# Filling a sorted-row buffer in DRAM from a constant in DRAM, earlier in the queue

### What is the reference?

```
x = x + L0_xattn(layernorm(x), ctx)      # channel attention
x = x + L0_ffn(layernorm(x))             # 32 experts, top 8 tokens each
x = x + L1_xattn(layernorm(x), ctx)      # rotary, 16 heads, window of 32
# L1_ffn(layernorm(x)):
logits = xf @ Wr.T + br
expert_idx = argmax(logits, axis=-1)
h = relu(einsum('td,efd->etf', xf, W1) + b1[:, None, :])
y = einsum('etf,edf->etd', h, W2) + b2[:, None, :]
x = x + y[expert_idx, arange(T)]
```

### What was edited?

The tile view `blank`, POOL's two instructions and the semaphore `blank_ready` go. A new input `blank` of 128 x 257 values in DRAM holds 128 ready rows; the fill copies it 65 times, DRAM to DRAM, each copy one contiguous run of 128 x 257 values. Fill and sorting constants stand right behind the last expert weights in the queue, ahead of the wait for `rot_done`. VectorE's wait for the fill ahead of `pick(0, 4)`, which overwrote the tile, goes; POOL's wait before the scatters stays.

```diff
-        blank = gates[:, 0:XW]
@@ sync
             for g in range(RING + 1, NG):
                 sp.wait_ge(o_done, g - RING + 1)
                 sp.dma_start(in_ring[slot_of(g)][:, 1], a["w2"][:, g]).then_inc(w2_in[g], 16)
+            sp.wait_ge(xn_ready, 2)
+            sp.dma_start(rows[:, 0:SORTS], a["sort"]).then_inc(sort_in, 16)
+            sp.dma_start(sorted_x.rearrange("(b p) d -> b (p d)", p=P),
+                         a["blank"].rearrange("p d -> (p d)").unsqueeze(0).broadcast_to([FREE_ROW // P + 1, P * XW])).then_inc(blank_stored, 16)
             sp.wait_ge(rot_done, 2 * HG)
             sp.dma_start(cx[:], a["fb2"]).then_inc(fb2_in, 16)
-            sp.wait_ge(xn_ready, 2)
-            sp.dma_start(rows[:, 0:SORTS], a["sort"]).then_inc(sort_in, 16)
-
-            sp.wait_ge(blank_ready, 2)
-            sp.dma_start(sorted_x.rearrange("(b p) d -> p b d", p=P), over(blank, FREE_ROW // P + 1)).then_inc(blank_stored, 16)
             sp.wait_ge(s1_ready, NT)
@@ gpsimd
             inverse_root(2)
-            pool.wait_ge(ffn0_ready, 1)
-            pool.wait_ge(sort_in, 16)
-            nc.gpsimd.memset(blank[:, 0:2 * D], 0.0).then_inc(blank_ready, 1)
-            nc.gpsimd.tensor_copy(blank[:, 2 * D:XW], rows[:, SORT_FREE:SORT_FREE + 1]).then_inc(blank_ready, 1)
@@ vector
                     route(0, 3, 1)
-                    dve.wait_ge(blank_stored, 16)
                     pick(0, 4)
@@ inputs
+    x["blank"] = con(np.zeros((P, 2 * D)), np.full((P, 1), T)).astype(np.float32)
```

More of the change, by code:

```diff
@@ L184, in build @@
         fb1_in, fb2_in, fw_in, sort_in = sem("fb1_in"), sem("fb2_in"), sem("fw_in"), sem("sort_in")
-        blank_ready, blank_stored, sorted_stored = sem("blank_ready"), sem("blank_stored"), sem("sorted_stored")
+        blank_stored, sorted_stored = sem("blank_stored"), sem("sorted_stored")
         xs_in = [sem(f"xs_in{b}") for b in range(NB)]
```

### Where does the old version spend its time?

The page is one execution under the profiler, slowest core; times in us unless marked ns, Lnnn a source line. Parts: engine busy times, 40 slices in busy tenths (PEclk is TensorE's granted clock), DMA queues, the critical chain, the costliest instruction groups (busy, mean ns, idle before and its releaser), DMA issues.

```text
span 229.7 us, 6968 instructions
## 1 busy us (share of the span) xinstructions
PE 174.0 (76%) x2847; PEld 119.6 (52%) x2847; DVE 156.3 (68%) x357; ACT 86.7 (38%) x145; POOL 96.1 (42%) x87
## 2 busy tenths in 40 slices
PE   0489785569999959878497688997988214999990
PEld 0453252132554533324145578886786103899990
DVE  1729998862664639599869998999854450666760
ACT  0865902015433225400105354544642011777740
POOL 6720063244322444099954444343105820055554
PEclk9999997557999999999979999999999755799998
DMA  6999999204772021999991000005930214441000
GB/s 224 396 429 417 424 412 421 98 0 138 255 263 83 1 80 37 303 291 312 283 274 37 6 3 3 6 3 191 428 123 26 102 59 115 117 137 32 20 21 7
DMA packets 15711, 37.77 MB, mean 164 GB/s; under 512 B 1328, under 2 KB 12082, under 8 KB 13376
## 3 DMA queue, kind: packets, MB, share of 16 engines
q1 hardware_dynamic: 14816, 35.75, 44.9%
q0 software_dynamic: 864, 1.58, 2.0%
HBM read 27.19 MB, written 10.59 MB: 164 GB/s over the span
## 4 chain that ended last, share of the span: by engine, by line
PE 41%; DVE 28%; issue 10%; POOL 9%; ACT 5%; DMA 4%; SPq 1%; POOLq 1%; DVEq 0%; ACTq 0%
PE ps L1100 7%; PE ps L1108 6%; PE ps L898 4%; PE ps L809 4%; PE ps L976 3%; PE ps L916 3%; DVE r L661 3%; DVE small L668 2%; DVE r L670 2%; POOL r L317 2%; POOL r L318 2%; DVE small L664 2%; DMA cols<-in_cols 2%; PE ps L908 2%; PE ps L1040 2%
## 5 line engine op out<-in xcount | busy, mean ns | idle before, releaser
L317 POOL TENSOR_TENSOR r<-r 128x512 f32<-128x512 f32 x13 | 16.5, 1273 | 46.5 <-DVE r L557 46.4
L376 POOL DMA_INDIRECT out<-r,token x15 | 14.7, 979 | 26.4 <-DVE token L769 24.9
L344 POOL TENSOR_TENSOR r<-r,small 128x1024 f32<-128x1024 f32 x8 | 15.3, 1918 | 14.2 <-DVE small L664 14.2
L461 ACT ACTIVATE r<-r 128x1024 f32<-128x1024 f32 x8 | 8.5, 1058 | 29.4 <-POOL r L344 29.4
L774 DVE TENSOR_TENSOR r<-ps,r 128x512 f32<-128x512 f32 x15 | 10.4, 692 | 12.2 <-PE ps L1100 6.7
L809 PE MATMUL ps<-xnT,wq 128*128 128x512 f32 x32 | 16.6, 650 | 2.4 <-DVE r L557 2.4
L976 PE MATMUL ps<-r 32*64 32x64 f32 x1024 | 14.7, 235 | 4.9 <-issue 3.9
L1100 PE MATMUL ps<-r 128*128 128x128 f32 x120 | 17.6, 296 | 0.9 <-ACT r L495 0.9
L556 DVE TENSOR_TENSOR r<-ps,con 128x1024 f32<-128x1024 f32 x13 | 15.8, 1218 | 3.2 <-PE ps L809 2.5
L809 PE MATMUL ps<-cxT,wk 128*128 128x512 f32 x32 | 17.3, 672 | 0.0
L976 PEld LDWEIGHTS ps<-r 32*64 32x64 f32 x1024 | 12.7, 134 | 8.7 <-issue 7.0
(11 more groups left out here) (176 smaller groups left out, 356.8 us busy)
## 6 DMA issues: line engine op xcount, KB each, us to landing
r<-in_w SPq DMA_DIRECT2D x16, 1024.0 KB, 12.2
sorted_x<-gates SPq DMA_DIRECT2D x1, 8352.5 KB, 31.9
r<-in_fw SPq DMA_DIRECT2D x2, 2048.0 KB, 11.1
r<-sorted_x SPq DMA_DIRECT2D x15, 128.5 KB, 2.1
x<-in_x SPq DMA_DIRECT2D x1, 512.0 KB, 3.9
cxT<-in_ctxT SPq DMA_DIRECT2D x1, 512.0 KB, 4.8
wk<-in_wk SPq DMA_DIRECT2D x1, 512.0 KB, 6.4
wv<-in_wv SPq DMA_DIRECT2D x1, 512.0 KB, 7.0
```

Source lines behind the costliest of these rows:

```text
L317: nc.gpsimd.tensor_tensor(dst(n, 2 * c), rc[r][:, 0], rs[r][:, 1], ALU.subtract)
L344: nc.gpsimd.tensor_tensor(sm[:, t % 3], sm[:, t % 3], each(mx1[:, t % 3], S), ALU.subtract).then_inc(s1_shifted, 1)
L376: nc.gpsimd.indirect_dma_start(a["out"], bass.IndirectOffsetOnAxis(token[:, b:b + 1], 0), ysb[:, b], None, bounds_check=T - 1, oob_is_err= ...
```

### How fast was the old version?

| what | value |
|---|---|
| time, median of 3 (lowest to highest) | 231.88 us (231.54 to 232.95) |
| profiled execution: time, span | 231.56 us, 229.7 us |
| PE, DVE, ACT, POOL busy | 174.0, 156.3, 86.7, 96.1 us |
| mean granted TensorE clock | 0.915 |
| HBM read, written | 27.19 MB, 10.59 MB |
| fill `sorted_x<-gates`: size, issue to landing | 8352.5 KB, 31.9 us |
| first scatter (L355) starts | 174.97 us |
| the two POOL instructions of the fill (L336, L337) | 0.31 and 0.21 us |

### Faster or slower?

The kernel now needs 1.4% less time.

The changed kernel took 228.74 us as the median of 7 runs (227.90 to 232.34), against 232.95 us for the kernel before in the same comparison; the ratio is 0.986, with an interval of 0.9814 to 0.9906, so it is about 1.4% faster, 3.3 us. Times are medians of all executions, while ratios compare only executions in the faster of two states; a second comparison (the changed kernel five times, 227.41 to 232.41 us, median 230.97 us, against 232.37 us before) had only one such execution of the changed kernel and gives no ratio.

A forecast was written before the change was run, and what follows sets the result against it. VectorE was taken to set the pace from about 95 to 170 us. Its wait was to fall from 2.50 to about 0.8 us, passed on to the end: 231.88 - 1.8 gives about 230.1 us, range 228.8 to 232.2 us.

The forecast's parts named there:

- The sum: Stop from 3.66 to about 1.95 us, VectorE's wait from 2.50 to about 0.8 us: gain 1.7 us, then 231.88 - 1.8.
- TensorE's 3.66 us stop: In a burst of small matmuls: TensorE idle, marked "issue", read as an instruction fetch by DMA, stretched by the fill.
- VectorE's 2.50 us wait: Before the masking at 116.77 us: VectorE waits in one piece for scores that TensorE finished late.
- The way to the other side: DRAM-to-DRAM fill takes 64 us, saturates DMA up to 130 us, stop at 130 us stretched 1.7 us: 233.5 us; no own chance.
- a later stop: At 130.29 us, DMA engines idle (0.02): TensorE stop of the same kind, 1.95 us, also read as an instruction fetch.
- the upper bound: At the masking at 116.77 us: the gain is at most VectorE's whole wait, 2.5 us.

### Why was the prediction right, and where its sum was off?

The forecast was 230.1 us, a gain of 1.8 us from 231.88 us; the changed kernel took 228.74 us, 1.4% less than the kernel before (interval 0.94% to 1.86%). Both 228.74 us and the ratio times the time before (0.986 x 231.88 = 228.6 us, with its interval 227.6 to 229.7 us) lie 0.1 to 0.2 us below the range of 228.8 to 232.2 us, whose lower end the interval covers, and the chance of faster by over 1%, which happened, had been given 0.34 against 0.56 for a change within 1%. The direction and the mechanism were right, the size was too small: the forecast of 230.1 us lies above the interval. The sum also had a slip, as its gain was 1.7 us in one line and 1.8 us in the next.

- **The cause.** The forecast said that TensorE's 3.66 us stop in the middle of the second scores was an instruction fetch stretched by the fill, and that VectorE's 2.50 us wait for those scores was what the change could win. This is shown, and it is the main cause of the gain: with the change the stop is gone, and VectorE's first two maskings of the scores start 4.65 us apart instead of 7.23 us. With the fill issued late but copied from DRAM the stop was 3.21 us and the ratio 1.0015. With the fill issued early from an SBUF tile there was no stop and the ratio was 0.9915. With 16 more matmuls ahead of the scores the stop moved from behind the 49th to behind the 33rd matmul. The 16.5 KB instruction packet started 5.3 us after the start of the first scores under the fill, and 1.4 us after it without, and in five traces with the stop TensorE went on 2.4 to 2.9 us after the packet's start. That the packet is TensorE's is inferred from this; the profile names no engine for it.
- **The removed instructions.** That POOL's two instructions (0.52 us) were worth nothing agrees with the runs: with them and VectorE's waits put back into the changed kernel the ratio was still 0.986 (0.9788 to 0.9932).
- **Where the fill lands.** It was forecast at about 99 us by the old duration of 31.9 us; the DMA engines came to rest by 102 us. That is ahead of the second scores at 111.94 us, and of the instruction packet at 109.6 us.
- **The copy from DRAM to DRAM.** The way to the other side was that it would take twice as long. It did not: issued at 92.71 us, the late copy kept the DMA engines busy until 122 us, so about 29 us. Issued early, beside other loads, it took about 35 us (66.44 to 102 us).
- **The step that was mis-sized.** "The stop shrinks from 3.66 to about 1.95 us, so VectorE's wait falls from 2.50 to about 0.8 us." The 1.95 us were taken from a later stop with idle DMA engines, as the price of a fetch with no traffic. The stop measured 0, and the gain at that place was 2.58 us, the upper bound that the forecast had named. A stop is not the duration of a fetch; it is what is left of it after the instructions that are still there have run. With the packet 1.4 us after the first scores start and 2.4 to 2.9 us more until TensorE can go on, the block is there 3.8 to 4.3 us after that start (an estimate from these traces), just before TensorE needs it at 4.5 us. The later stop isn't fixed either: it was 1.95 us before, and 0.55 us in the changed kernel with POOL's work back, where TensorE had waited 4.33 us for VectorE ahead of it.
- **Who sets the pace.** The forecast had VectorE set the pace from about 95 us on. Up to the first scores it was POOL: in the kernel before, POOL was busy for 5.95 of the 6 us from 102 to 108 us against VectorE's 5.48 us, and its rotations are on the chain that ended last. The sum isn't touched, as the stop lies behind them.
- **What is passed on.** That VectorE is busy behind this place and hands the gain on to the end was right: in the pair of executions that are alike up to the first masking, 2.6 us were gained at the second, 2.56 us at the fifth and 3.2 us at the first scatter.
- **What stays open.** From the first to the eighth masking the profiled execution of the change gained 2.1 us (45.08 against 47.15 us) and the one with POOL's work back 3.1 us (44.06 us). The part beyond the stop's 2.6 us comes and goes between executions, and in a second comparison of the two kernels the medians of all executions were only 0.6% apart (230.97 and 232.37 us). So the stop's 2.6 us are firm (4.64 to 4.65 us between the first two maskings in four traces without it), and the 3.3 us are not. The variant that filled 35 of the 65 blocks early and 30 from 92.36 us on had no stop either and only 0.5% less time (0.9946). Its profiled execution gained 2.65 us from the first to the eighth masking and lost 2.55 us ahead of the first, 0.90 us of it before the fill is issued and 1.65 us in a fall of the clock; whether its other executions lost it there too isn't known.

### What carries over to other kernels?

A large transfer that nobody waits for is not always free: here it held up a small instruction block that TensorE needed. Try to put it where the engines use few instructions per microsecond, and look for bursts of small matmuls (here 128 matmuls and as many weight loads in 1.6 us) under a full DMA row in the profile. An idle time marked "issue" that falls into the middle of a uniform group, and always behind the same number of instructions, is likely such a fetch; adding a few instructions ahead of it and seeing it move is a cheap proof. Price it by the wait of the engine that sets the pace; the whole of that wait is the upper bound, and here it was reached (a gain of 2.58 us for a wait of 2.50 us), where the difference to another stop gave too little.

### What did the runs show that was not expected?

The granted clock moves these times by more than half of what the stop does. Right behind the 32 experts, 24 matmuls of the value projection took 5.37 us in the trace of before and 7.04 us in the profiled execution of the change, at a granted clock of 1.00 and 0.83 over 84 to 94 us; it fell to 0.50, the lower of its two levels (1.2 of 2.4 GHz), at 86 to 88 us, after TensorE had been busy for 1.09 and 0.66 us in two stretches of 2 us. The kernel before, with 0.87 and 0.88 us there, kept 1.00, so that little work alone doesn't tell when it falls. The windows of the profiled change, with the usual columns:

```profile
80.00:82.00 2.00, 1.09 (x8) 0.86 (x8) 0.20 (x2) 0.75 (x1) 1.79 (x2) 1.00 0.72 263
82.00:84.00 2.00, 0.66 (x4) 0.42 (x4) 0.96 (x1) 0.28 (x1) 0.75 (x1) 1.00 0.73 263
84.00:86.00 2.00, 1.65 (x36) 0.86 (x38) 0.85 (x1) 0.30 (x1) 0.00 (x0) 0.74 0.99 345
86.00:88.00 2.00, 2.00 (x8) 0.60 (x6) 1.90 (x11) 0.00 (x0) 0.02 (x1) 0.50 0.73 296
```

This dip costs the chain 1.6 us (the first masking starts at 110.58 us instead of 109.54 us although the stage began 0.60 us sooner), of the 2.3 us by which that execution lies above the median. An early fill alone doesn't make it: the changed kernel with POOL's work put back, with its fill in flight at the same time (DMA share 0.85 over 84 to 94 us), had a clock of 1.00 there, while an execution of the kernel with its whole fill late, from DRAM, had 0.83. Whether early traffic makes the fall more frequent is open: the two variants with a part of the fill early also had 0.83, and so early traffic may have a part in their small or missing gain (ratios 0.9946 and 1.0027).

A second loss can follow a stop of the instruction fetch. With a second, late fill added to the changed kernel, issued at 98.66 us, stops of 3.93 and 2.27 us came, the granted clock was 0.50 for some 8 us behind the latter, and the kernel took 237.97 us, 2.5% more than the kernel before. Whether the stop made the clock fall isn't shown.
